# Key products for groups of three batches in a graph-attention layer on one core

## The diff under test

The batches are cut into groups of 2, 3, 3, 3, 3 and 2 (`starts` = 0, 2, 5, 8, 11, 14) where they were eight pairs. `bd`, `khc`, `gh` and `gl` hold three batches, and a pass over the query weights takes 120 columns for a group of three where it took 80. The passes behind the prologue lie in batches 1, 4, 7, 10 and 13. To make room, `wth` and `wtl` hold two of the five transposed chunks, and the other three stand in `xh` and `xl`, the parts of x; the scratch of the dynamic DMAs is 8192 bytes. A pad `gap` is put among the prologue's tiles, with `c4` behind it.

```diff
+WA = 2
+GB = 3
...
-        bd = sb("bd", [P, GD, 2, 2, M])
+        bd = sb("bd", [P, GD, GB, 2, M])
...
-        khc = sb("khc", [P, 2, GD, M])
+        khc = sb("khc", [P, GB, GD, M])
...
-        gh, gl = sb("gh", [P, FC, 2, S], F32R), sb("gl", [P, FC, 2, S], F32R)
+        gh, gl = sb("gh", [P, GB, FC, S], F32R), sb("gl", [P, GB, FC, S], F32R)
...
-        wth, wtl = sb("wth", [P, WC, N], F32R), sb("wtl", [P, WC, N], F32R)
+        wth, wtl = sb("wth", [P, WA, N], F32R), sb("wtl", [P, WA, N], F32R)
...
+        starts = [0, *range(2, B, GB)]
+        sizes = [e - b for b, e in zip(starts, starts[1:] + [B])]
+
+        def group(b):
+            return max(k for k, first in enumerate(starts) if first <= b)
+
+        def next_group(b):
+
+            return starts.index(b + 1) if b + 1 in starts else None
+
+        def wt_high(c):
+            return wth[:, c, :] if c < WA else xh[:, c - WA, :]
+
+        def wt_rest(c):
+            return wtl[:, c, :] if c < WA else xl[:, c - WA, :]
...
-        def g_bank(u, r):
-            return aff[:, u % G2, r, 0:SH].rearrange("p (b g e) -> p b g e", b=2, g=2)
+        def g_bank(pair, u, r):
+            return aff[:, u % G2, r, 0:sizes[pair] * SH // 2].rearrange("p (b g e) -> p b g e", b=sizes[pair], g=2)
...
-                            mm = nc.tensor.matmul(aff[:, k, r, 0:SH].rearrange("p (b g h d m) -> p g d b h m", b=2, g=2, h=2, d=D)[:, hg % 2, d],
-                                                  wq[rows, hg, d, f * P:(f + 1) * P], bd[rows, hg * D + d], start=True, stop=True)
+                            bank = aff[:, k, r, 0:sizes[pair] * SH // 2].rearrange("p (b g h d m) -> p g d b h m", b=sizes[pair], g=2, h=2, d=D)
+                            mm = nc.tensor.matmul(bank[:, hg % 2, d], wq[rows, hg, d, f * P:(f + 1) * P], bd[rows, hg * D + d, 0:sizes[pair]],
+                                                  start=True, stop=True)
...
-                pair = i + 1 if ahead >= 1 and slot == 1 else None
-                scores(b, slot, i)
+                pair = next_group(b)
+                scores(b, slot, group(b))
...
-                nc.scalar.activation(wth[:, c, :], wt_bank(b, c), ACT.Copy).then_inc(s_wth, 1)
+                nc.scalar.activation(wt_high(c), wt_bank(b, c), ACT.Copy).then_inc(s_wth, 1)
...
-    nc = bacc.Bacc("TRN2", target_bir_lowering=False, num_devices=1)
+    nc = bacc.Bacc("TRN2", target_bir_lowering=False, num_devices=1, dynamic_dma_scratch_size=8192)
```

More of the change, by code:

```diff
@@ L109, in build @@
             [("kvh", feats, F32R)],
-            [("c4", [D * QG, B, M], F32)],
             [("ones_r", [P, P], F32R)],
@@ L113, in build @@
             [("qrow", [B, F], F32)],
+            [("gap", [P, FC * N], F32)],
+            [("c4", [D * QG, B, M], F32)],
             [("sfkvh", feats, F32R)],
@@ L193, in build, with g_part @@
         KEYS = (3, 3, 3, 1)
-        def g_part(g, u, r):
+        def g_part(g, pair, u, r):
             f, k = u // G2, u % G2
-            return g[:, f].rearrange("p b (g r e) -> p r b g e", g=HG, r=2)[:, r, :, 2 * k:2 * k + 2]
-        def g_bank(u, r):
-            return aff[:, u % G2, r, 0:SH].rearrange("p (b g e) -> p b g e", b=2, g=2)
+            return g[:, 0:sizes[pair], f].rearrange("p b (g r e) -> p r b g e", g=HG, r=2)[:, r, :, 2 * k:2 * k + 2]
+        def g_bank(pair, u, r):
+            return aff[:, u % G2, r, 0:sizes[pair] * SH // 2].rearrange("p (b g e) -> p b g e", b=sizes[pair], g=2)
         def key_bank(g):
@@ L260, in load_k @@
             def load_k(pair):
-                sp.dma_start(khc[:].rearrange("p b g m -> p (b g m)"),
-                             kh_dram[:, bass.ds(pair * (2 * GD * M), 2 * GD * M)]).then_inc(s_khin, 16)
+                sp.dma_start(khc[:, 0:sizes[pair]].rearrange("p b g m -> p (b g m)"),
+                             kh_dram[:, bass.ds(starts[pair] * GD * M, sizes[pair] * GD * M)]).then_inc(s_khin, 16)
             def load_c(b):
@@ L338, in batch @@
             def batch(b, slot, i, ahead):
-                if ahead == 2 and slot == 0:
-                    sp.wait_ge(s_bd, i + 1)
-                    load_k(i + 1)
+                if b in starts[:-1]:
+                    sp.wait_ge(s_bd, group(b) + 1)
+                    load_k(group(b) + 1)
                 if ahead == 2:
@@ L507, in key_products @@
                 if u < 2 and not first:
-                    pe.wait_ge(s_z, pair * (2 * T) - 1 + u)
+                    pe.wait_ge(s_z, starts[pair] * T - 1 + u)
                 if u >= 2:
@@ L528, in last_scores @@
                         for i, (s, g) in enumerate(((sh, gh), (sh, gl), (sl, gh))):
-                            mm = nc.tensor.matmul(aff[:, t % 2, half, 0:SH], s, g[:, f, slot, half * SH:(half + 1) * SH],
+                            mm = nc.tensor.matmul(aff[:, t % 2, half, 0:SH], s, g[:, b - starts[group(b)], f, half * SH:(half + 1) * SH],
                                                   start=(f == 0 and i == 0), stop=(f == FC - 1 and i == 2))
@@ L598, in attend_rest @@
                 pe.wait_ge(s_z, b * T + T)
-                if slot == 1 and pair is not None:
+                if pair is not None:
                     pe.wait_ge(s_gl, pair * GU + GU)
@@ L612, in attend @@
                 ends = b < B - 1 or j >= 2
-                mm = parts(pv_bank(j), tuple(va[:, j, t].rearrange("p h e -> p (h e)") for t in range(2)), (wth[:, j + 1, :], wtl[:, j + 1, :]), False, ends)
+                mm = parts(pv_bank(j), tuple(va[:, j, t].rearrange("p h e -> p (h e)") for t in range(2)), (wt_high(j + 1), wt_rest(j + 1)), False, ends)
                 if ends:
@@ L707, in k_blocks @@
                     r = slice(h * DH, (h + 1) * DH)
-                    last = nc.scalar.activation(bd[r, :, :, h % 2, :], khc[r].rearrange("p b g m -> p g b m"), ACT.Copy)
+                    last = nc.scalar.activation(bd[r, :, 0:sizes[pair], h % 2, :], khc[r, 0:sizes[pair]].rearrange("p b g m -> p g b m"), ACT.Copy)
                 last.then_inc(s_bd, 1)
@@ L713, in evict_g @@
                 for r in range(2):
-                    hi = nc.scalar.activation(g_part(gh, u, r), g_bank(u, r), ACT.Copy)
+                    hi = nc.scalar.activation(g_part(gh, pair, u, r), g_bank(pair, u, r), ACT.Copy)
                 hi.then_inc(s_gh, 1)
@@ L835, in batch @@
                 n, other = b + 1, 1 - slot
-                next_g = ahead >= 1 and slot == 1
+                next_g, pair = next_group(b) is not None, next_group(b)
                 if next_g:
-                    k_blocks(i + 1)
+                    k_blocks(pair)
                 if ahead >= 1 and b > 0:
@@ L850, in batch @@
                     if next_g and t == T - 1:
-                        evict_g(i + 1, 0)
-                        evict_g(i + 1, 1)
+                        evict_g(pair, 0)
+                        evict_g(pair, 1)
                     if ahead == 0 and t == T - 1:
@@ L873, in batch @@
                     if next_g and f >= 1:
-                        evict_g(i + 1, G2 * f)
-                        evict_g(i + 1, G2 * f + 1)
+                        evict_g(pair, G2 * f)
+                        evict_g(pair, G2 * f + 1)
                 if ahead == 0:
@@ L886, in batch @@
                 if next_g:
-                    evict_g(i + 1, GU - 2)
-                    evict_g(i + 1, GU - 1)
+                    evict_g(pair, GU - 2)
+                    evict_g(pair, GU - 1)
                 for c in range(2, WC):
@@ L927, in g_low @@
                 for r in range(2):
-                    lo = nc.vector.tensor_tensor(g_part(gl, u, r), g_bank(u, r), g_part(gh, u, r).bitcast(F32), ALU.subtract)
+                    lo = nc.vector.tensor_tensor(g_part(gl, pair, u, r), g_bank(pair, u, r), g_part(gh, pair, u, r).bitcast(F32), ALU.subtract)
                 lo.then_inc(s_gl, 1)
@@ L932, in wt_low @@
                 dve.wait_ge(s_wth, upto(b, c))
-                nc.vector.tensor_tensor(wtl[:, c, :], wt_bank(b, c), wth[:, c, :].bitcast(F32),
+                nc.vector.tensor_tensor(wt_rest(c), wt_bank(b, c), wt_high(c).bitcast(F32),
                                         ALU.subtract).then_inc(s_wtl, 1)
@@ L1216, in batch @@
                 if next_g:
-                    g_low(i + 1, 0)
-                    g_low(i + 1, 1)
+                    g_low(pair, 0)
+                    g_low(pair, 1)
                 total(b, slot, 3)
@@ L1225, in batch @@
                 if next_g:
-                    g_low(i + 1, 2)
-                    g_low(i + 1, 3)
+                    g_low(pair, 2)
+                    g_low(pair, 3)
                 if ahead == 2 and next_g:
@@ L1233, in batch @@
                 if next_g:
-                    g_low(i + 1, 4)
-                    g_low(i + 1, 5)
+                    g_low(pair, 4)
+                    g_low(pair, 5)
                 wt_low(b, slot, 0)
@@ L1238, in batch @@
                 if next_g:
-                    g_low(i + 1, 6)
```

(3 more changed lines are left out.)

## The program it belongs to

```python
row_zero = exp_v.sum(-1) == 0
q_exp = jnp.where(row_zero[..., None], 0.0, q[:, None, :])
vcq = jnp.concatenate([exp_v, q_exp], axis=-1)
self_feat = vcq @ W_self.T + b_self
output = self_feat
for d in range(2):
    A = adj_f if d == 0 else jnp.swapaxes(adj_f, 1, 2)
    A = A[:, :, :NONGT, :]                       # NONGT = 20
    cond = A.sum(-1)
    vb = A @ w_bias + b_bias
    output = output + _gat_attention(self_feat, cond, vb, Wq[d], bq[d], Wk[d], bk[d], Wout[d], bout[d])
return exp_v + jax.nn.relu(output)

# _gat_attention:
qh = (self_feat @ Wq.T + bq).reshape(B, N, H, dh)
kh = (kv @ Wk.T + bk).reshape(B, ng, H, dh)      # kv = self_feat[:, :20]
aff = jnp.einsum('bnhd,bmhd->bnhm', qh, kh) * (1.0 / np.sqrt(dh))
aff = jnp.where(mask, aff, NEG) + label_bias[:, :, None, :]
w = jax.nn.softmax(aff, axis=-1)
out_t = jnp.einsum('bnhm,bmf->bnhf', w, kv)
out = jnp.einsum('bnhf,hgf->bnhg', out_t, Wout) + bout.reshape(H, F // H)
```

## Baseline

| | |
|---|---|
| time, median of 3 runs | 636.12 us (634.47 to 636.45) |
| profiled execution: its own time | 634.17 us |
| its span | 632.2 us |
| PE busy | 623.9 us (99%), 4303 instructions |
| PEld busy | 546.4 us (86%) |
| DVE busy | 531.6 us (84%) |
| POOL busy | 435.5 us (69%) |
| ACT busy | 391.3 us (62%) |
| chain that ended last | PE 94%, DVE 3%, DMA 1%, POOL 1%, issue 1% |
| share of that chain by L549 (scores) | 35% |
| share of that chain by L517 (key products) | 10% |

### One profiled run, no edit

How to read it: one execution, slowest core, us unless ns; L and a number is a source line. 1 busy time by engine, 2 the same in 40 slices (tenths; PEclk the granted TensorE clock), 3 DMA queues, 4 the chain that set the end, 5 groups by cost and what they waited for, 6 DMA issues and landing times.

```text
span 632.2 us, 11257 instructions
## 1 busy us (share of the span) xinstructions
PE 623.9 (99%) x4303; PEld 546.4 (86%) x4303; DVE 531.6 (84%) x802; ACT 391.3 (62%) x777; POOL 435.5 (69%) x400
## 2 busy tenths in 40 slices
PE   9999999999999999999999999999999999999996
PEld 6977888889898898889898898889898898889893
DVE  4898899979897888879897888879897888877676
ACT  5657748857485656757485656757485656753442
POOL 0312387976977587966977587966977587967952
PEclk9999999999999999999999999999999999999999
DMA  8977527855856394836856385925856385835152
GB/s 323 413 271 193 138 78 216 208 175 127 258 130 197 76 279 98 267 82 127 256 127 199 74 234 146 275 75 122 258 130 198 74 239 141 262 86 122 46 135 77
DMA packets 54756, 109.57 MB, mean 173 GB/s; under 512 B 27887, under 2 KB 37871, under 8 KB 47983
## 3 DMA queue, kind: packets, MB, share of 16 engines
q1 hardware_dynamic: 52542, 93.13, 46.9%
q0 software_dynamic: 2160, 15.73, 13.9%
HBM read 88.05 MB, written 20.78 MB: 172 GB/s over the span
## 4 chain that ended last, share of the span: by engine, by line
PE 94%; DVE 3%; DMA 1%; POOL 1%; issue 1%; ACT 0%; SPq 0%
PE aff L549 35%; PE aff L517 10%; PE gen L478 10%; PE gen L479 9%; PE gen L480 9%; PE tp L561 4%; PE aff L478 3%; PE aff L480 3%; PE aff L479 3%; PE aff L606 2%; PE gen L561 1%; PE tp L478 1%; PE tp L479 1%; PE tp L480 1%; DVE wol L1051 1%; DMA qT<-in_qT 1%
## 5 line engine op out<-in xcount | busy, mean ns | idle before, releaser
L549 PE MATMUL aff<-gh,sfl 128*128 128x320 f32 x504 | 114.8, 309 | 0.0
L549 PE MATMUL aff<-gh,sfh 128*128 128x320 f32 x504 | 114.8, 309 | 0.0
L549 PE MATMUL aff<-gl,sfh 128*128 128x320 f32 x504 | 114.8, 309 | 0.0
L1259 POOL TENSOR_TENSOR xl<-x,xh 128x512 fp32r<-128x512 f32 x62 | 85.3, 1421 | 34.9 <-ACT xh L684 34.9
L1266 POOL TENSOR_TENSOR z<-cb,bx 128x640 f32<-128x640 f32 x64 | 98.7, 1577 | 10.7 <-PE tp L480 10.2
L478 PE MATMUL gen<-xh,w1h 128*128 128x512 f32 x256 | 104.9, 410 | 0.0
L479 PE MATMUL gen<-xl,w1h 128*128 128x512 f32 x256 | 101.2, 395 | 0.0
L480 PE MATMUL gen<-xh,w1l 128*128 128x512 f32 x256 | 101.2, 395 | 0.0
L857 ACT ACTIVATE z<-z 128x640 f32<-128x640 f32 x64 | 47.3, 739 | 74.0 <-POOL z L1278 72.0
L1263 POOL TENSOR_TENSOR sfl<-sff,sfh 128x512 fp32r<-128x512 f32 x48 | 61.2, 1291 | 44.5 <-ACT sfh L702 44.5
L1278 POOL TENSOR_TENSOR z<-z,mx 128x640 f32<-128x640 f32 x63 | 81.6, 1296 | 13.5 <-DVE mx L973 13.4
(11 more groups left out here) (155 smaller groups left out, 1218.6 us busy)
## 6 DMA issues: line engine op xcount, KB each, us to landing
x<-in_x SPq DMA_DIRECT2D x16, 1024.0 KB, 9.5
xn<-in_xn SPq DMA_DIRECT2D x31, 512.0 KB, 5.8
sff<-in_x POOLq DMA_DIRECT2D x15, 1024.0 KB, 8.6
out_y<-sff SPq DMA_DIRECT2D x15, 1024.0 KB, 4.9
msk<-in_mask SPq DMA_DIRECT2D x17, 880.0 KB, 7.7
cb<-c_scratch SPq DMA_DIRECT2D x16, 320.0 KB, 6.7
nz<-nz_scratch SPq DMA_DIRECT2D x16, 256.0 KB, 3.4
wkT<-in_wkT SPq DMA_DIRECT2D x4, 512.0 KB, 8.1
```

The source lines that it names most:

```text
L549: mm = nc.tensor.matmul(aff[:, t % 2, half, 0:SH], s, g[:, f, slot, half * SH:(half + 1) * SH], start=(f == 0 and i == 0), stop=(f == FC - ...
L1259: nc.gpsimd.tensor_tensor(xl[:, c, :], x[:, c, :], xh[:, c, :].bitcast(F32), ALU.subtract).then_inc(s_xl, 1)
```

## Expected

The prediction took TensorE, through its own queue, to bound the kernel where the change acts. From 636.1 us, 17.2 go for two passes; 2 for wide bursts and 1 for waits come back: about 622 us, range 617 to 632.

## Measured

The kernel now needs 1.2% less time.

| | before | after |
|---|---|---|
| time, median | 635.43 us (634.47 to 636.45) | 626.93 us (626.34 to 627.77) |
| ratio, 95% interval | | 0.9876 (0.9863 to 0.989) |
| span of the profiled execution | 632.2 us | 624.9 us |
| TensorE instructions | 4303 | 4047 |
| PE busy | 623.9 us (99%) | 609.7 us (98%) |

The change makes the kernel 8.5 us faster (1.2%); 622 us had been forecast. From the page of the kernel after: the span, the busy time of the engines, and the engines' shares of the chain that ended last.

What follows compares the result with a forecast made beforehand.

Steps and rivals of the forecast that it cites:

- the loads of the weights set a burst of key products: TensorE's key-product bursts: weight loads are the limit, 104 ns a pair; 120 columns would stream for 102 ns, just below.
- the two 64-row halves of a product run side by side: TensorE's key products: 80 columns take 68 ns to stream, so the two 64-row halves must run side by side.
- 104 ns a pair: Weight loads in a TensorE burst: 14 span 0.86 us, starts some 52 ns apart, so 104 ns a pair.
- 17.2 us for the two passes: TensorE's key products: eight groups become six, each with four bursts and 8.6 us, so 2 x 8.6 = 17.2 us go.
- 2 us for the longer bursts: TensorE's wide groups: 16 wide bursts, each 0.1 to 0.2 us longer, give back about 2 us.
- the transposed weights in the place of x's parts bring no wait: The parts in x's place are written after x's last reader, which adds no wait.
- 1 us to the waits for wider evictions: VectorE's four lower parts grow from 1.69 to 2.5 us; TensorE may wait 0.3 us per wide group, 1 us in all.
- the slack of one burst: Between VectorE's lower parts and TensorE's next burst: the burst at 206.45 began 0.47 us after they ended at 205.98.
- 636.1 us: Time of the whole kernel before, from which the forecast's sum starts.

## Review

### Why the kernel became faster, and by less than forecast

The kernel became 8.5 us faster (635.43 to 626.93 us) because two of eight passes over the query weights are gone and a pass costs TensorE nearly the same at 120 columns as at 80. A batch with a pass took 39.81 us and one without 31.31, so two passes are worth 17.0 us. Some 11 us of that were taken back, because VectorE and ScalarE became the ones that TensorE waits for: 7 us in the four batches with a wide pass and 4 in the plain batches that now follow a plain one. Some 2 us came on top because tiles moved to other addresses.

- The forecast said that the loads of the weights set a burst of key products, so that wider products cost little: that width costs little is borne out. A burst of 32 instructions took 1.92 us with 40 columns, 1.94 with 80 and 1.98 with 120. The forecast also inferred that the two 64-row halves of a product run side by side, and the traces show it: the halves start 7 ns apart, and the next pair 112 ns later at all three widths. The forecast had 104 ns a pair, because it spread 14 loads evenly that come in pairs. That it is the loading that takes the 112 ns, and not another fixed cost of a pair, was argued and not tried. The Trainium skill, "TensorE: Matmul & The Clock Gate", section "LDWEIGHTS (loading the stationary operand)", also has the load go by the weights' columns (P / 1.2 ns, an estimate of 107 ns for 128); the trace fits that, with 112 ns for a pair of such loads that run side by side, whatever the moving columns.
- It counted 17.2 us for the two passes: right, 17.0.
- It allowed 2 us for the longer bursts: over-sized. 16 wide bursts at 0.034 us more are 0.5 us.
- It said that the transposed weights in the place of x's parts bring no wait: right. With that and the halved scratch alone, and groups of two as before, the kernel took 634.54 us against 634.59.
- It gave 1 us to the waits for wider evictions: this term failed. Wide batches took 41.3 us (the first 42.67) against 39.81 (40.04), 7.2 us in all. The lower parts were sized rightly (2.35 us for four, 2.5 forecast), but their growth was set against the slack of one burst. It adds up from burst to burst: VectorE's lower parts come ahead of its addition of the query term to self_feat (`add_query`), ScalarE's next copies come behind a copy of self_feat (sfh) that waits for that `add_query`, and the next lower parts wait for those copies. The lower parts began 1.97, 2.21 and 2.28 us behind the start of the first, second and third burst in the kernel before, and 2.64, 3.35 and 4.35 us in the changed one. With products of 120 columns and evictions of 320, a batch took 39.83 us: the width of the evictions is the cause. With VectorE's 1.2 us of row sums moved out of that chain, the waits fell from 5.2 to 1.2 us and the time to 622.5 us.
- It left out what the new order of batches does: the missing step. Four plain batches now stand behind a plain batch and took 32.1 us instead of 31.1. At the end of each plain batch a subtraction of VectorE stands up to 1.9 us instead of 0.68 when it begins inside an addition on GpSimd (each time it ended 0.55 us after that addition), and the next batch starts late on VectorE. A batch with key products made up for that; a second plain one can't. With that subtraction moved behind two others the kernel took 623.33 us and those batches 31.15; the same edit in the kernel before changed nothing (634.62 us). The Trainium skill, "GPSIMD Engine Reference", section "Specifications", says that GpSimd shares its SBUF interfaces with VectorE and that VectorE's instructions with two SBUF inputs contend with it. The trace agrees: the subtraction has two SBUF inputs, while the addition next to it, which has one input in PSUM, took 673 to 693 ns throughout.
- It did not see that moving the tiles would help. xh and xl, and all tiles behind them, begin at other addresses because two tiles ahead of them grew, and the self_feat matmuls run 2% closer. With the batches in groups of two as before and 1920 unused bytes put ahead of xh the kernel took 632.42 us, and 634.54 without these bytes, so some 2 us of the 8.5 were not the change's idea at all.

- It started from 636.1 us, the median of three runs of the kernel before; 23 later runs have 634.6.

In the forecast's own terms: 634.6 - 17.0 + 0.5 for bursts + some 7 for the waits in wide batches + 4 for plain batches behind plain ones - 2 for addresses, about 627 us, against 626.93 measured. That this lies within the forecast's 617 to 632 us is in part luck: 10 us of waits were missed, and 5 us of that were offset by a start that was 1.5 us too high, 1.5 us too much for the bursts and 2 us of moved tiles that nobody had in mind. With the subtraction moved and the row sums moved the kernel took 617.41 us: more than the 5 us that the forecast missed was there to be had, in the order of two engines that were not the limit before.

### What to carry to other kernels

When one engine is busy for 99% of the span and is relieved, ask what every other engine's chain through the same stage will be: add up the growth of all links in it, not that of one against its slack. Lay the work out by batch before and after; a change in the rhythm (which kind of batch follows which) can turn a stall that cost nothing into one that counts. And where a change moves tiles, try the old algorithm at the new addresses before crediting the algorithm.

### What the runs showed of the hardware beyond that

The rate of the self_feat matmuls depended a little on where tiles lie. With the same instructions, a plain batch took 31.31, 31.25 or 31.15 us with 0, 960 or 1920 bytes ahead of xh and xl; score matmuls kept their 14.08 us a batch. Whether it is xh and xl, which these matmuls read, or a tile behind them, which moved as well, and which relation of addresses matters, stays open.

TensorE's clock fell in the run with passes of different widths, where products of 80 and 40 columns stood in batches 4 and 7, with evictions still 480 wide. The stretches of batches 4 and 7 behind the wait ahead of the fourth burst (PE, PEld, DVE, ACT and POOL busy, PE clock granted, DMA share, GB/s):

```profile
242.00:246.00 4.00, 3.65 (x34) 3.26 (x35) 3.79 (x7) 2.67 (x6) 4.00 (x4) 0.72 0.14 58
246.00:250.00 4.00, 4.00 (x30) 2.99 (x30) 3.12 (x5) 2.11 (x5) 1.50 (x1) 0.85 0.07 24
...
351.00:356.00 5.00, 5.00 (x21) 4.24 (x20) 2.95 (x6) 1.63 (x3) 2.55 (x2) 0.50 0.00 0
```

From 351 to 356 us the granted clock was 0.50, the lower of its two levels (1.2 of 2.4 GHz), with TensorE busy all the time; ahead of it stood a wait of 1.33 us and a burst of 40 columns. These two batches took 42.83 and 44.43 us, longer than the 41.3 of full-width ones, though they did less. In the changed kernel a wait of 1.18 us with bursts of 120 columns left the clock at 1.00 from 242 to 250 us. Closer still: in the same run as the falls, batch 1 had bursts of 120 columns and waited 1.25 us ahead of its fourth, as long as batch 4 with its 80 columns, and the clock stayed at 1.00 there (136 to 140 us).

The clock also fell in the last batch of the run in which VectorE's sfl subtraction alone was moved: it stood at 0.50 from 611 to 614 us, behind 3 us in which TensorE was busy for 1.47 us. With the row sums moved as well TensorE was as little busy there (1.54 of 3 us), and the clock stayed at 1.00. The last batch took 31.89 us in the one and 30.29 in the other, so some 1.5 us of a kernel's time hang on it, and two gains may seem to add up to more than their sum. Why the clock fell in the one and not in the other stays open.
